# One-hot column numbers and the output bias read from PSUM in a fused graph and attention layer

## The edit

The numbers 0 to 63 of the columns are copied in float32 into columns 400 to 463 of banks 0 and 1, and the groups' one-hots read them there instead of in the bfloat16 tile `iota_w` in SBUF. The output bias is copied to columns 128 to 383 of the same banks once the lookups are over, and the addition of the bias reads it there. The lookups now use columns 0 to 391 of a bank, four tiles and then three instead of five and two. TensorE waits for a one-hot before a lookup or a stashed sum writes the bank that it reads. In a pair, the bias is added before the one-hot in the group place "b", not behind it.

```diff
+        COLS = [pb[s][:, 400:400 + W] for s in range(2)]
+        BOUT = [pb[s][:, 128:128 + D] for s in range(2)]
...
-                                    iota_w[:, :].unsqueeze(1).to_broadcast([P, k, W]),
+                                    COLS[s].unsqueeze(1).to_broadcast([P, k, W]),
...
             if 0 in ks:
                 wait(pe, S["acc"], added)
+                pe.wait_ge(S["oh"], added + 2)
...
             pe.wait_ge(S["acc"], added)
+            pe.wait_ge(S["oh"], added + 2)
...
-                V.tensor_tensor(yy[:, s, t, :], yy[:, s, t, :], boB[:, :], ALU.add).then_inc(y, 1)
+                V.tensor_tensor(yy[:, s, t, :], yy[:, s, t, :], BOUT[bank], ALU.add).then_inc(y, 1)
...
-        LOOK = ((0, 1, 2, 3, 4), (5, 6))
+        LOOK = ((0, 1, 2, 3), (4, 5, 6))
...
+            def bias_to_psum(s, n):
+                V.tensor_copy(BOUT[s], boB[:, :]).then_inc(S["rows_p"], 1)
+                dve.wait_ge(S["rows_p"], n)
...
             def turn(g):
                 dve_group_add(dve, g, g % 2)
+                if g < NT - NS + 2:
+                    bias_to_psum(g % 2, g - (NT - NS) + 3)
                 dve_onehot(dve, g + 2, g % 2)
...
                 add("b")
+                if more:
+                    dve_a_y1(dve, j + 1, 1 - s, at_["b"][2] if at_ else 0)
                 onehot("b")
                 if more:
-                    dve_a_y1(dve, j + 1, 1 - s)
                     dve_a_y2(dve, j + 1, 1 - s)
...
+                for s in range(2):
+                    V.tensor_copy(COLS[s], iota[:, 0:W]).then_inc(S["rows_p"], 1)
+                dve.wait_ge(S["rows_p"], 2)
                 dve_onehot(dve, 0, 0)
```

More of the change, by code:

```diff
@@ L264, in build @@
             "bn bnm t_ra t_rc t_mid t_lo zclear split zero_l psum0 "
[1 row of a table removed]
+            "rows_p sidx sidx0 gat0 gat1 oh half agg acc "
             "sg0 sg1 sg2 so0 so1 so2 s_lo s_row s_pc s_c3 late_w "
@@ L686, in build, with dve_a_y1 @@
         NST = 12
-        def dve_a_y1(dve, j, s):
+        def dve_a_y1(dve, j, s, bank):
             V, st, y = nc.vector, S["st"], S["y"]
@@ L1768, in pairs_begin @@
                 if grouped:
-                    turn(GP0 - NS + 1)
-                dve_a_y1(dve, 0, 0)
+                    dve_group_add(dve, GP0 - NS + 1, (GP0 - NS + 1) % 2)
+                dve_a_y1(dve, 0, 0, (GP0 - NS + 1) % 2)
+                if grouped:
+                    dve_onehot(dve, GP0 - NS + 3, (GP0 - NS + 3) % 2)
                 dve_a_y2(dve, 0, 0)
@@ L1914, in general @@
                 tiles(kv)
+                for s in range(2):
+                    bias_to_psum(s, s + 1)
                 dve_mid(dve, no_turn)
```

## What the kernel has to compute

```python
xn = layernorm(x)
H  = l2_normalize_rows(xn)
msg = (H @ W_gcn)[src] * (dinv[src] * dinv[dst])[:, None]
z_local  = segment_sum(msg, dst) + b_gcn
z_global = beta / n * (H @ (H.T @ H) @ W_V)
gnn = l2_normalize_rows(relu(z_local + z_global))
k, v = instance_norm(heads(xn @ w_k)), instance_norm(heads(xn @ w_v))
mix = (q @ (k.T @ v) / N) @ w_out + b_out          # 8 heads of 64
x = x + gnn + mix
x = x + ffn(layernorm(x))      # shared MLP and two of four experts
```

## The kernel as it stood

| | before |
|---|---|
| median of three runs | 2305.3 us |
| profiled execution, its span | 2303.98 us, 2302.2 us |
| busy: TensorE, VectorE, ScalarE, GpSimd | 1895.6, 1386.2, 958.6, 1648.0 us |
| chain that ended last, by engine | GpSimd 41%, issue 23%, TensorE 22%, DMA 7%, VectorE 4% |
| TensorE idle until gathered rows land | 216.9 us |
| granted TensorE clock, mean | 0.96 |

### Its profile

The page is one execution under the profiler, slowest core; times in us unless marked ns, Lnnn a source line. Parts: engine busy times, 40 slices in busy tenths (PEclk is TensorE's granted clock), DMA queues, the critical chain, the costliest instruction groups (busy, mean ns, idle before and its releaser), DMA issues.

```text
span 2302.2 us, 51644 instructions
## 1 busy us (share of the span) xinstructions
PE 1895.6 (82%) x16790; PEld 1366.6 (59%) x16790; DVE 1386.2 (60%) x4845; ACT 958.6 (42%) x2528; POOL 1648.0 (72%) x1694
## 2 busy tenths in 40 slices
PE   4008988898888988857989898899989999898777
PEld 4005665666566666545666666666666666676555
DVE  9796555565556555434666666656666565666544
ACT  8774444444444444313334343434434343343323
POOL 7747777777777777777777777777777777777760
PEclk9999999999999999978999999999999999999889
DMA  9896666666666666655656666666565665656650
GB/s 329 282 363 200 196 183 179 189 190 192 175 188 188 188 188 169 190 165 157 183 167 173 176 173 174 172 176 176 168 179 172 173 179 170 174 170 175 174 160 15
DMA packets 186394, 425.36 MB, mean 185 GB/s; under 512 B 36323, under 2 KB 102926, under 8 KB 186110
## 3 DMA queue, kind: packets, MB, share of 16 engines
q0 software_dynamic: 107072, 331.26, 50.3%
q1 hardware_dynamic: 79038, 90.56, 11.9%
HBM read 380.41 MB, written 41.28 MB: 183 GB/s over the span
## 4 chain that ended last, share of the span: by engine, by line
POOL 41%; issue 23%; PE 22%; DMA 7%; DVE 4%; ACT 1%; SPq 1%; DVEq 0%; POOLq 0%; ACTq 0%
POOL G L301 41%; PE bank L477 6%; DMA G<-table,sidx 5%; PE bank L320 3%; PE bank L790 2%; DMA table<-G 2%; PE bank L523 1%; PE bank L658 1%; SPq L1092 1%; PE bank L941 1%; PE bank L413 1%; PE bank L530 1%; DMA zT<-in_x 1%; PE bank L651 1%; PE bank L938 1%
## 5 line engine op out<-in xcount | busy, mean ns | idle before, releaser
L301 POOL DMA_INDIRECT G<-table,sidx x1591 | 1544.8, 971 | 546.5 <-issue 520.0
L320 PE MATMUL bank<-oh,G 128*128 128x64 bf16 x9546 | 345.2, 199 | 220.8 <-DMA G<-table,sidx 216.9
L320 PEld LDWEIGHTS bank<-oh,G 128*128 128x128 bf16 x9546 | 325.8, 102 | 267.6 <-DMA G<-table,sidx 134.9
L477 PE MATMUL bank<-wkv,arena 128*128 128x512 f32 x784 | 367.3, 612 | 0.0
L790 PE MATMUL bank<-arena,w 128*128 128x256 f32 x1176 | 284.3, 393 | 0.0
L790 PEld LDWEIGHTS bank<-arena,w 128*128 128x128 f32 x1176 | 226.2, 196 | 56.5 <-issue 25.0
L477 PEld LDWEIGHTS bank<-wkv,arena 128*128 128x128 f32 x784 | 148.7, 201 | 149.4 <-issue 149.4
L799 ACT ACTIVATE arena<-bank,hb 128x256 f32<-128x256 f32 x294 | 123.2, 470 | 269.2 <-PE bank L790 269.2
L503 DVE TENSOR_REDUCE arena<-arena 128x16 f32<-128x1024 f32 x98 | 119.4, 1219 | 164.5 <-ACT arena L488 163.9
L658 PE MATMUL bank<-mp,arena 128*128 128x512 f32 x392 | 186.3, 598 | 0.0
L307 DVE TENSOR_TENSOR oh<-dloc,iota_w 128x448 bf16<-128x448 bf16 x228 | 141.1, 619 | 6.3 <-issue 6.3
(11 more groups left out here) (261 smaller groups left out, 2974.6 us busy)
## 6 DMA issues: line engine op xcount, KB each, us to landing
G<-table,sidx POOLq DMA_INDIRECT x1591
arena<-in_x SPq DMA_DIRECT2D x194, 128.0 KB, 2.8
table<-G SPq DMA_DIRECT2D x49, 384.0 KB, 5.4
out_rows<-arena SPq DMA_DIRECT2D x97, 128.0 KB
zT<-in_x SPq DMA_DIRECT2D x13, 896.0 KB, 14.5
arena<-stash SPq DMA_DIRECT2D x10, 896.0 KB
stash<-w POOLq DMA_DIRECT2D x23, 384.0 KB, 6.3
arena<-srow SPq DMA_DIRECT2D x10, 448.0 KB, 4.7
```

The costliest lines, as they stand in the source:

```text
L301: pool.indirect_dma_start(G[:, s * K + j, :], None, table, bass.IndirectOffsetOnAxis(ap=sidx[:, n:n + 1], axis=0)).then_inc(S[f"gat{s}"], 16)
L320: last = nc.tensor.matmul(AGG[s][:, c, :], G[:, s * K + j, o_:o_ + P], oh[:, s, j, :], start=(j == 0 and part == 0 and c == 0), stop=(j == ...
L477: last = nc.tensor.matmul(pb[bank][:, :], ttk[:, s, c, :], wkv[:, c, half * INNER:(half + 1) * INNER], start=(c == 0), stop=(c == 1))
```

## A guess before measuring

The prediction took GpSimd's gathers to set the pace where the change acts: of about 29 us removable, 12 arrive in the pairs and 5 among the tiles, less 1 for added work, so 16 us less: 2289 us, range 2278 to 2299.

## Timing with the edit

New time over old: 0.9862, so faster.

The changed kernel takes 2272.01 us, the median of four runs from 2269.17 to 2274.79 us, against 2305.8 us before (the three runs above and a fourth): a ratio of 0.9862 with a 95% interval from 0.9841 to 0.9884, or 33.8 us less. The profiled execution took 2269.17 us, the fastest of the four, with a span of 2266.1 us against 2302.2 us before.

What follows compares the result with a forecast made beforehand.

Steps and rivals of the forecast that it cites:

- its mechanism: GpSimd's gathers: one starting during a one-hot with both sources in SBUF takes 1.33 us, not 0.95; PSUM sources free it.
- the operation itself would not become slower: VectorE's one-hot: it should keep its 0.62 us with a source in PSUM.
- a subtraction: VectorE operation with one of two sources in PSUM: a gather starting while it runs keeps 0.95 us.
- a random phase in the gathers' period: GpSimd's gathers: an operation holding the engine for L delays it by about L squared over 2.5 us, period 1.25 us.
- the one-hots: VectorE's 228 one-hots, each holding GpSimd 0.54 us: 27 us of gather delay.
- the bias: VectorE's 98 bias additions, each holding GpSimd 0.375 us: 5.5 us of gather delay.
- two other operations: Two other VectorE groups with both sources in SBUF: some 12 us of gather delay, within a 44 us total.
- the second stage, the pairs: Pairs, where GpSimd is the chain: about 12 us of its share expected back.
- the first, the tiles: First tiles, TensorE 88% busy and alternating with GpSimd in the chain: perhaps 5 us of 11 arrive.
- added work: Added copies, waits and the later third one-hot: cost about 1 us.
- The share of TensorE in the chain of waits: First tiles: TensorE alternates with GpSimd in the chain, so perhaps 5 us of 11 arrive.
- new waits of TensorE: Waits before the looked-up sums: if they hold TensorE, groups arrive late and the kernel ends slower, about 2312 us.

## Afterwards

### Why the prediction was right in its mechanism and too small in its size

**The cause.** The kernel became 33.8 us faster mainly because its one-hots no longer have both sources in SBUF. With the column numbers alone put back into SBUF the kernel took 2301.3 us instead of 2272.0: the one-hots' place is worth 29.3 us. With the bias alone put back it took 2277.8 us, 5.8 us more; as the trace shows only 3.4 us of that where the bias is added, the bias is worth some 3 to 6 us. (Each is the difference from the changed kernel, and the parts need not add up.)

**How it works: right.** The prediction said that an operation of VectorE with both sources in SBUF holds up the gathers that GpSimd starts meanwhile, that one in PSUM does not, and that the operation itself would not become slower. In the earlier trace rows the one-hot starts at 703.88 us, and VectorE's next instruction in the kernel before 0.54 us later:

```profile
704.42 0.28 DVE L1831 COPY zT<-arena 128x256 f32 x1
```

The gather from 703.99 us takes 0.38 us more than 0.95; if it was held from its start on, it was free at 704.37 us, an estimate from its row. Over the whole trace before, the 44 gathers that start 0.05 to 0.2 us behind a one-hot take from 1.23 to 1.39 us, and the 38 that start within 0.3 us behind L513, the other operation of the earlier trace rows, whose source `bank` is in PSUM, take 0.94 or 0.95 us. With the column numbers in SBUF, even in float32, gathers that start 0.05 to 0.2 us behind a one-hot take 1.307 us; with them in PSUM they take 0.945 us. The one-hot takes 613 ns instead of 619. That rows of one size cost VectorE the same with a source in PSUM could be read from the trace before: a float32 TENSOR_TENSOR of 128 x 256 with a source in `bank` takes 420 and 416 ns (L931, L949), one with both in SBUF 424 and 415 ns (L642, L699). (L513, which the prediction took for a subtraction, is a multiplication; the argument does not depend on it.) A gather is not held for the whole of the one-hot's time in the profile: one that started 0.15 us into a 0.62 us one-hot took 1.29 us, 0.34 us extra, where the one-hot had 0.47 us left to run.

**How much GpSimd time goes away: right in the total, less so in its terms.** The prediction estimated 29 us, from the length of each operation and a random phase in the gathers' period. The gathers' busy time fell from 1544.8 to 1514.6 us, 30.2 us. Of the terms, the one-hots had stretched gathers by about 25 us, with one long stretch of 1.8 us beside a memset counted in, where the prediction had 27, and the bias by 5.0 where it had 5.5. Its check of the sum against the measured 40 us of stretch rested on 12 us for two other operations, which measure 5.5. So that its total came near to 40 us is in part luck.

**How much of it arrives: wrong, and the step that failed.** Of those 29 us the prediction let 12 arrive in the second stage, the pairs, and 5 of 11 in the first, the tiles, took 1 us off for added work, and came to 16 us. For the tiles it argued that TensorE is 88% busy (704.5 of the 805 us from 168 to 973 us) and alternates with GpSimd in the chain of waits. In fact about all arrived, in both stages. With the tiles' one-hots alone put back into SBUF, GpSimd's gathers took 12.6 us more and the kernel 13.6 us more, and the stage of tiles went from 780.7 us back to 798.5 us. Being 88% busy did not let TensorE set the pace, as its idle time was waiting for rows: among the tiles before the change it waited 78.3 us for gathers, while GpSimd waited only 15.5 us for TensorE, never longer than 1.5 us. The share of TensorE in the chain of waits was misread: the chain runs through TensorE behind each such wait, however short the wait was. For the discount among the pairs the prediction named no wait at all. From the 691st gather, early among the pairs, to the last the time became 18.5 us shorter, where the one-hots and the bias had stretched gathers by some 17 us.

**What was expected to be given back: not seen.** The prediction set aside about 1 us for added waits and the later one-hot, and saw the danger in new waits of TensorE. GpSimd's wait for TensorE did not grow: it was 26.5 us before and 18.9 us after, all of the difference among the tiles (15.5 and 7.7 us). With the bias alone put back into SBUF, which leaves the work of the tiles as it is after the change, the wait among them was 11.7 us, so about half of the difference can be chance. The lookups of four and three tiles, alone in the kernel before, made it 0.18% faster (interval 0.06 to 0.31%), and the wait among the tiles was 11.7 us, too. With the tiles' one-hots put back and these lookups kept, it was 14.7 us. Why these waits shrink is not settled.

### What to carry to other kernels

When one engine issues gathers back to back, look at how far its mean instruction lies above the median, and find in the timeline which operation of its neighbour runs when the long ones start: here 25 ns a gather were 40 us, and moving one source of a 0.6 us and of a 0.4 us operation to PSUM took about 70% of it away. To judge how much of a saving arrives, take the waits of the engine that is to become faster, not the busy share of the others; here an engine that waited 26 us in 2000 passed on about all that it saved. In this kernel free columns of two PSUM banks in use held the column numbers and the bias, with waits of the banks' writers for the readers, and the one-hot and the addition that read them there took 613 and 412 ns, against 619 and 415 ns before.

### What the runs showed of the hardware

The type of the second source did not matter: the one-hot with a float32 source in SBUF stretched gathers as much (1.307 us on average, 0.05 to 0.2 us into it) as the bfloat16 one had (1.316 us).

The hold is shorter than the one-hot's time in the profile. In the kernel before, gathers that started 0.05 to 0.1 us into a one-hot of 0.62 us took 1.36 us on average (14 of them), those 0.2 to 0.25 us into it 1.23 us (8), and those 0.5 to 0.55 us into it 0.946 us (14), as if nothing ran. So the hold ends about 0.5 us after the one-hot's start, by these averages, an estimate from the time each took above 0.946 us. The prediction reckoned with 0.54 us; with 0.5 us its own sum gives 23 us for the one-hots, as measured without the long stretch told next.

A one-hot can hold a gather before it has itself begun. In the kernel before, near the start, a gather and VectorE's work beside it:

```profile
177.10 2.76 POOL L301 DMA_INDIRECT G<-table,sidx  x1 [0.30 <-issue]
...
176.38 2.19 DVE L1836 MEMSET zT<- 128x2560 f32 x1 [0.48 <-issue]
178.49 0.56 DVE L307 TENSOR_TENSOR oh<-dloc,iota_w 128x448 bf16<-128x448 bf16 x1
```

and in the changed kernel:

```profile
176.59 0.95 POOL L303 DMA_INDIRECT G<-table,sidx  x1 [0.30 <-issue]
177.84 0.94 POOL L303 DMA_INDIRECT G<-table,sidx  x1 [0.30 <-issue]
...
176.25 2.19 DVE L1853 MEMSET zT<- 128x2560 f32 x1 [0.48 <-issue]
178.36 0.56 DVE L309 TENSOR_TENSOR oh<-dloc,bank 128x448 bf16<-128x448 bf16 x1
```

The memset alone holds no gather: those that start beside it in the changed kernel take 0.95 and 0.94 us. With a one-hot from SBUF behind it, the gather from 177.10 us takes 1.81 us more than 0.95; if it was held from its start on, it was free at 178.91 us, an estimate from these rows, and the one-hot ran from 178.49 to 179.05 us. It is so in all four kernels that have this one-hot read SBUF (2.76 to 2.84 us) and in neither of the two that have it read PSUM.

A copy from SBUF to SBUF with a single source stretches a gather a little as well. In the changed kernel the float32 copy of 128 x 256 that clears sums (L1845, 0.31 us) is followed within 0.02 to 0.12 us by eight gathers: the three within 0.03 us take 0.95 us, the five from 0.04 to 0.11 us take 0.99 to 1.06. All eight average 0.998 us, about 0.05 us a gather more than the median of 0.946.

GpSimd's gathers also have a gap of their own. Fourteen times, every 112 gathers, it idles 2 us or more beyond the usual 0.30 us, at the same gathers before and after the change, and no run here shows why.
